# Reordering the first steps of a two-layer kernel: weight loads, products, angle work and value gathers

### What does this kernel compute?

```python
# first layer
c = einsum('bij,bkj->bik', x, weight[adapter_ids])          # condition: one 512x512 adapter per sequence
y = c @ W_base.T + b_base
z = einsum('bth,erh->bter', c, lora_A[active])              # 4 active of 16 experts, rank 8
alpha = softmax(log(prior + 1e-12) + (c @ router_W.T + router_b)[..., active])
x = x + y + 2.0 * sum_e alpha_e * (z_e @ lora_B_e.T)
# second layer: attention over 512 cached keys (16 pages of 32) and 128 new ones
q, k, v = x @ Wq.T, x @ Wk.T, x @ Wv.T                      # 32 query heads, 8 key heads, D = 128
q, k = rope(rmsnorm(q) * q_w, pos), rope(rmsnorm(k) * k_w, pos)   # pos = cache_seqlen + token
o = softmax(mask(q @ [k_cache[pages], k].T / sqrt(128))) @ [v_cache[pages], v]
h = fwht(o @ Wo.T)
s = max(abs(h)) / 448
x = x + (fp8(h / s) @ weight_q.T) * s * scales + bias
```

### What does the change do?

In the first layer ScalarE, not SyncE, asks for the first input and for the first half of the base weights; SyncE asks for the first adapter weights at once, then for the second half of the base weights, then for the second input and adapter. TensorE does the base product of sequence 0 after the condition product of sequence 1, not before. On VectorE the second half of the angle reduction is put behind the low halves of the base weights, and the factors of the table go to the end of step 1; ScalarE takes the sines in step 1 behind the high part of the condition, ahead of the exponential of the router. GpSimd adds the bias to x ahead of the rotary table, in each step.

In attention the wait of SyncE for all odd stores of the scratch input moves from step 0 to step 1. ScalarE copies the new keys' high part ahead of the weights' high part in step 1. GpSimd issues the gather for step 2 at the start of step 1, behind the sum and norm factors for step 2, instead of at the end of step 0; the gather for step 3 goes to the end of step 1, instead of ahead of the probabilities' scaling.

```diff
--- before.py
+++ after.py
@@ -344,12 +344,10 @@
 
                     _, adapters = nc.values_load_multi_w_load_instructions(
                         t["ids"][0:1, B * NPP:B * NPP + 2], engines=[sp.engine], min_val=0, max_val=ADAPTERS - 1)
-                    for u in two:
-                        sp.dma_start(xt[u][:, :], flat(t["xt"][u:u + 1])).then_inc(s_xt[u], 16)
-                        sp.dma_start(wc[u][:, :], flat(t["adapter_w"][bass.ds(adapters[u], 1)])).then_inc(s_wc[u], 16)
-                        if u == 0:
-                            for j in two:
-                                sp.dma_start(w0[:, 2 * j:2 * j + 2, :], t["w0"][:, 2 * j:2 * j + 2, :]).then_inc(s_w0[j], 16)
+                    sp.dma_start(wc[0][:, :], flat(t["adapter_w"][bass.ds(adapters[0], 1)])).then_inc(s_wc[0], 16)
+                    sp.dma_start(w0[:, 2:4, :], t["w0"][:, 2:4, :]).then_inc(s_w0[1], 16)
+                    sp.dma_start(xt[1][:, :], flat(t["xt"][1:2])).then_inc(s_xt[1], 16)
+                    sp.dma_start(wc[1][:, :], flat(t["adapter_w"][bass.ds(adapters[1], 1)])).then_inc(s_wc[1], 16)
                     sp.dma_start(lora_b[:, :], t["lora_b"]).then_inc(s_lora, 16)
                     sp.dma_start(page_i[:, :], t["page_of_row"]).then_inc(s_pages, 16)
                     sp.dma_start(seq_i[:, :], t["seq"]).then_inc(s_seq, 16)
@@ -434,8 +432,6 @@
                     pe.wait_ge(ev["zst_out"], st.past(-3))
                     nc.tensor.transpose(zt_bank[:, 0:S], zs[:, :], ident[:, :]).then_inc(ev["zt_put"], 1)
 
-                if st.fixed and st.value == 1:
-                    base_product()
                 if st.has(-2, B) and not (st.fixed and st.value == 2):
                     adapter_transpose()
                 if st.has(0, B):
@@ -482,7 +478,7 @@
                     first_projections(nc, shared, 1, last_adapter_and_queries).then_inc(ev["proj"], 1)
                 elif st.has(-2, B):
                     adapter_product()
-                if st.has(-1, B) and not last_base and not (st.fixed and st.value == 1):
+                if st.has(-1, B) and not last_base:
                     base_product()
                 if last_base:
 
@@ -506,6 +502,8 @@
             act.dma_start(small[:, :], t["small_rows"].partition_broadcast(128)).then_inc(s_rows, 16)
             act.dma_start(ints[:, :], t["ints"].partition_broadcast(128)).then_inc(s_rows, 16)
             act.dma_start(shared.ids[:, :], t["ids"]).then_inc(s_ids, 16)
+            act.dma_start(xt[0][:, :], flat(t["xt"][0:1])).then_inc(s_xt[0], 16)
+            act.dma_start(w0[:, 0:2, :], t["w0"][:, 0:2, :]).then_inc(s_w0[0], 16)
             for s in shared.by_engine["act"]:
                 act.sem_inc(s, 1)
             act.wait_ge(s_rows, 32)
@@ -559,8 +557,7 @@
                 if st.fixed and st.value == B + 1:
                     table_stores()
                     stores()
-                if st.fixed and st.value == 1:
-                    router_exp()
+                def waves():
                     act.wait_ge(s_sin, 1)
                     nc.scalar.activation(sin[:, :, :], angle[:, :, :], ACT.Sin).then_inc(s_sin, 1)
                     act.wait_ge(s_sin, 3)
@@ -574,7 +571,9 @@
                     nc.scalar.copy(w_hi[:, bass.ds(st.number(lambda v: v * WC), WC)], raw[p][:, :]).then_inc(ev["w_hi_a"], 1)
                 if not (st.fixed and st.value == B + 1):
                     table_stores()
-                if st.has(-1, B) and not (st.fixed and st.value in (1, B)):
+                if st.fixed and st.value == 1:
+                    waves()
+                if st.has(-1, B) and not (st.fixed and st.value == B):
                     router_exp()
                 if st.fixed and st.value == B + 1:
 
@@ -638,6 +637,12 @@
                     nc.gpsimd.tensor_tensor(w_lo[:, at], raw[p][:, :], w_hi[:, at].bitcast(F32),
                                             ALU.subtract).then_inc(ev["w_lo_a"], 1)
                 if st.has(-1, B):
+                    if st.fixed and st.value == 1:
+                        pool.wait_ge(s_wide, 16)
+                    q = st.parity(-1)
+                    pool.wait_ge(s_xn[q], st.loads(-1))
+                    nc.gpsimd.tensor_tensor(xn[q][:, :], xn[q][:, :], bias0, ALU.add).then_inc(ev["xb_out"], 1)
+                if st.has(-1, B):
 
                     if st.fixed and st.value == 1:
                         pool.wait_ge(s_sin, 4)
@@ -651,12 +656,6 @@
                             last = nc.gpsimd.tensor_tensor(table[:, k, j], factor[:, k, j],
                                                            wave[:, bass.ds(b, 1), :].to_broadcast([128, 2, half]), ALU.mult)
                     last.then_inc(ev["rope_out"], 1)
-                if st.has(-1, B):
-                    if st.fixed and st.value == 1:
-                        pool.wait_ge(s_wide, 16)
-                    q = st.parity(-1)
-                    pool.wait_ge(s_xn[q], st.loads(-1))
-                    nc.gpsimd.tensor_tensor(xn[q][:, :], xn[q][:, :], bias0, ALU.add).then_inc(ev["xb_out"], 1)
                 if st.fixed and st.value == B:
 
                     pool.wait_ge(ev["rope_out"], st.past(-1))
@@ -730,6 +729,8 @@
                     chain(nc.vector.scalar_tensor_tensor(out=cos[:, :, :], in0=turns[:, :, :], scalar=-part,
                                                          in1=cos[:, :, :], op0=ALU.mult, op1=ALU.add))
 
+            def sine_rest():
+
                 chain(nc.vector.tensor_scalar(turns[:, :, :], angle[:, :, :], 0.5 / PI, ROUND_INT, ALU.mult, ALU.add))
                 chain(nc.vector.tensor_scalar(turns[:, :, :], turns[:, :, :], -ROUND_INT, None, ALU.add))
                 for part in TWO_PI_PARTS:
@@ -741,6 +742,8 @@
                 nc.vector.tensor_scalar(angle[:, :, :], angle[:, :, :], PI_IN, -PI_IN, ALU.min, ALU.max).then_inc(s_sin, 1)
                 chain(nc.vector.tensor_scalar(turns[:, :, :], cos[:, :, :], PI / 2, PI_IN, ALU.add, ALU.min))
                 nc.vector.tensor_scalar(turns[:, :, :], turns[:, :, :], -PI_IN, None, ALU.max).then_inc(s_sin, 1)
+
+            def factors():
 
                 for k, scale in ((0, SCALE), (1, 1.0)):
                     w1, w2 = (norm_w[:, k * D + lo:k * D + lo + half] for lo in (0, half))
@@ -756,6 +759,7 @@
                 dve.wait_ge(s_w0_hi, c + 1)
                 at = slice(c * L0COLS, (c + 1) * L0COLS)
                 nc.vector.tensor_tensor(w0_lo[:, at], w0[:, c, :], w0_hi[:, at].bitcast(F32), ALU.subtract).then_inc(s_w0_lo, 1)
+            sine_rest()
 
             def body(st):
                 p, q = st.parity(), st.parity(-1)
@@ -785,8 +789,7 @@
                     nc.vector.tensor_tensor(ct_lo[p][:, :], ct_bank[p][:, :], ct_hi[p][:, :].bitcast(F32),
                                             ALU.subtract).then_inc(ev["ct_lo_out"], 1)
 
-                base_first = st.fixed and st.value == 1
-                if st.has(0, B) and not base_first:
+                if st.has(0, B):
                     condition_lo()
                 if st.fixed and st.value == 0:
                     angles_in_range()
@@ -813,8 +816,6 @@
                                                    scalar=rtotal[:, :],
                                                    in1=alpha[:, :].unsqueeze(2).to_broadcast([128, NE, RK]),
                                                    op0=ALU.mult, op1=ALU.mult).then_inc(ev["zs_out"], 1)
-                if base_first:
-                    condition_lo()
                 if last_base:
                     first_sum()
                     dve.wait_ge(ev["kc_hi"], step_done(0))
@@ -840,6 +841,8 @@
                     dve.wait_ge(ev["kn_hi"], step_done(0))
                     nc.vector.tensor_tensor(shared.kt_lo[:, L:KEYS], shared.ring[0][:, 0:S], shared.kt_hi[:, L:KEYS].bitcast(F32),
                                             ALU.subtract).then_inc(ev["kn_lo"], 1)
+                if st.fixed and st.value == 1:
+                    factors()
                 if st.fixed and st.value == 1:
                     dve.wait_ge(s_seq, 16)
                     chain(nc.vector.tensor_copy(seq_of[:, :], seq_i[:, :]))
@@ -939,7 +942,7 @@
                     sp.dma_start(flat(x1b_dram[B - 1:B]), shared.x1b_odd[:, :]).then_inc(shared.s_st[1], 16)
                     sp.dma_start(flat(x1t_dram[B - 1:B]), shared.x1t_odd[:, :].bitcast(F32)).then_inc(shared.s_st[1], 16)
                     sp.dma_start(shared.scales[:, :], t["scales"].partition_broadcast(128)).then_inc(s_scales, 16)
-                if st.fixed and st.value == 0:
+                if st.fixed and st.value == 1:
                     sp.wait_ge(shared.s_st[1], 16 * B)
                 if st.has(0, STEPS) and st.has(2, STEPS):
                     b = st.number(lambda v: (v + 2) & (B - 1))
@@ -1210,18 +1213,24 @@
                     act.wait_ge(s_k[st.parity()], st.loads(0, NPP))
                     act.wait_ge(ev["s_put3"], st.past(-1))
```

(45 more changed lines are left out.)

### What does the profiler show before the change?

The page is one execution under the profiler, slowest core; times in us unless marked ns, Lnnn a source line. Parts: engine busy times, 40 slices in busy tenths (PEclk is TensorE's granted clock), DMA queues, the critical chain, the costliest instruction groups (busy, mean ns, idle before and its releaser), DMA issues.

```text
span 1232.1 us, 30310 instructions
## 1 busy us (share of the span) xinstructions
PE 1191.4 (97%) x7096; PEld 1043.3 (85%) x7096; DVE 974.4 (79%) x2200; ACT 742.5 (60%) x1994; POOL 948.8 (77%) x1115
## 2 busy tenths in 40 slices
PE   6996999999999999999999999999999999999887
PEld 5985888888888888888888888888888888888765
DVE  6555888888888888888888888888888888788657
ACT  3225666666666666666666666666666666666522
POOL 2878888888888778887878888878888887888325
PEclk9999999999999999999999999999999999999999
DMA  7967443444444444444444444444444444442002
GB/s 285 321 228 232 120 115 106 120 123 121 123 111 108 116 125 121 121 117 108 111 125 121 121 117 110 110 125 122 120 117 115 104 125 120 122 117 76 18 18 102
DMA packets 203657, 155.22 MB, mean 126 GB/s; under 512 B 157161, under 2 KB 157290, under 8 KB 202610
## 3 DMA queue, kind: packets, MB, share of 16 engines
q1 hardware_dynamic: 191968, 130.35, 38.2%
q0 software_dynamic: 8192, 16.79, 4.7%
q10 hardware_dynamic: 3474, 7.81, 1.6%
HBM read 144.35 MB, written 10.51 MB: 126 GB/s over the span
## 4 chain that ended last, share of the span: by engine, by line
PE 83%; POOL 3%; DVE 2%; issue 2%; ACT 1%; POOLq 0%; DVEq 0%; ACTq 0%
PE slot L1073 17%; PE ring_pair L1042 11%; PE slot L162 7%; PE slot L160 7%; PE slot L161 7%; PE o_bank L160 6%; PE o_bank L161 6%; PE o_bank L162 6%; PE wo_bank L160 5%; PE wo_bank L162 5%; PE wo_bank L161 5%; PE ring_pair L1116 2%; POOL vraw L186 1%; POOL prob L1370 1%; PE ring_pair L1003 1%
## 5 line engine op out<-in xcount | busy, mean ns | idle before, releaser
L186 POOL DMA_INDIRECT vraw<-in_v_rows,rows x256 | 252.1, 985 | 116.0 <-issue 61.6
L1198 ACT CAST pt_hi<-ring_pair 128x512 fp32r<-128x512 f32 x320 | 187.1, 586 | 190.5 <-PE ring_pair L1042 189.8
L1370 POOL TENSOR_SCALAR prob<-prob,rsum 128x640 f32<-128x640 f32 x256 | 228.6, 909 | 60.4 <-DVE rsum L1487 60.3
L1258 ACT ACTIVATE prob<-score,nbias,rms 128x640 f32<-128x640 f32 x256 | 236.2, 922 | 41.3 <-DVE nbias L1481 41.1
L1409 DVE TENSOR_TENSOR pt_lo<-ring_pair,pt_hi 128x512 fp32r<-128x512 f32 x320 | 218.8, 684 | 48.8 <-ACT pt_hi L1198 48.6
L1477 DVE CUSTOM_DVE_ANT_0 score<-slot,mask 128x640 f32<-128x640 f32 x256 | 208.1, 813 | 1.5 <-ACT prob L1258 1.1
L1042 PE MATMUL ring_pair<-ident,prob 128*128 128x128 f32 x1280 | 191.6, 272 | 0.9 <-POOL prob L1370 0.9
L1042 PEld LDWEIGHTS ring_pair<-ident,prob 128*128 128x128 f32 x1280 | 156.8, 141 | 36.6 <-POOL prob L1370 1.7
L160 PE MATMUL slot<-w_hi,x1ts 128*128 (+1 forms) x512 | 178.3, 348 | 1.2 <-DMA x1ts<-x1t_scratch 1.2
L162 PE MATMUL slot<-w_hi,x1ts 128*128 (+1 forms) x512 | 172.8, 338 | 0.0
L161 PE MATMUL slot<-w_lo,x1ts 128*128 (+1 forms) x512 | 172.7, 337 | 0.0
(11 more groups left out here) (201 smaller groups left out, 2627.9 us busy)
## 6 DMA issues: line engine op xcount, KB each, us to landing
x1ts<-x1t_scratch SPq DMA_DIRECT2D x62, 512.0 KB, 3.8
raw<-in_weights SPq DMA_DIRECT2D x71, 320.0 KB, 2.9
mask<-mask_scratch SPq DMA_DIRECT2D x64, 320.0 KB, 3.3
kraw<-in_k_pages SPq DMA_DIRECT2D x1024, 16.0 KB
rope<-rope_scratch SPq DMA_DIRECT2D x64, 256.0 KB, 2.9
wc<-in_adapter_w SPq DMA_DIRECT2D x8, 1024.0 KB, 7.8
vraw<-in_v_rows,rows POOLq DMA_INDIRECT x256
x1t_scratch<-x1t ACTq DMA_DIRECT2D x5, 512.0 KB, 4.9
```

The costliest lines, as they stand in the source:

```text
L186: nc.gpsimd.indirect_dma_start(vraw[:, c, :], None, t["v_rows"], bass.IndirectOffsetOnAxis(rows[:, c:c + 1], 0)).then_inc(s_v, 16)
L1198: nc.scalar.copy(pt_hi[u][:, :], ring[kt % 2][:, :]).then_inc(ev[f"pt_hi_out{kt}"], 1)
L1258: nc.scalar.activation(prob[i0][:, h, :], score[h % 2][:, :], ACT.Exp, bias=nbias[:, h:h + 1], scale=rms[i0][:, h:h + 1], accum_out=psum_r ...
L1370: last = nc.gpsimd.tensor_scalar(prob[i0][:, h, :], prob[i0][:, h, :], rsum[:, h:h + 1], 1.0, ALU.mult, ALU.mult)
```

### What were the times without the change?

| | |
|---|---|
| time before, median of 3 | 1235.98 us (1234.31 to 1239.93) |
| the profiled execution | 1234.82 us, its span 1232.1 us |
| granted clock over the span | 0.996 |
| PE busy | 1191.4 us, 97% |
| PE weight loads busy | 1043.3 us, 85% |
| DVE busy | 974.4 us, 79% |
| POOL busy | 948.8 us, 77% |
| ACT busy | 742.5 us, 60% |
| first layer / attention boundary | about 97 us |

### What was predicted before the run?

TensorE, 97% busy, was taken to bound the run. First layer 2.6 + 0.3 + 0.6 + 0.5 = 4.0 us, plus attention 1.0, total 5.0: 1236.0 to 1231.0 us, range 1227.0 to 1235.5.

### Did it help?

The kernel needs nearly the same time, 0.34% less.

| | before | after |
|---|---|---|
| time, median of 20 | 1235.62 us (1233.0 to 1239.93) | 1231.61 us (1230.25 to 1234.4) |
| span of the profiled execution | 1232.1 us | 1228.3 us |
| granted clock over the span | 0.996 | 0.996 |
| PE busy | 1191.4 us | 1190.9 us |
| ratio | | 0.9966, 95% interval 0.9957 to 0.9976 |

The kernel is 4.0 us faster, 0.34%. TensorE does the same work and waits less.

A forecast was written before the change was run, and what follows sets the result against it.

The forecast's parts named there:

- The gap: First layer: TensorE's 2.61 us wait for the last low half of the base weights goes, filled by the second condition product; 2.6 us.
- the bias: First layer: adding the bias ahead of the table and the earlier small work take most of the 0.80 us wait; 0.6 us.
- The first load: First layer: adapter weights asked for 0.6 us earlier, but sharing the DMA engines with half of the base weights; gain 0.3 us.
- its case to the other side: Base weights asked for first delay adapter weights about 1.6 us; attention's moved stall is longer, drops the clock; about 1238 us.
- The clock: First layer: unbroken TensorE work may raise the clock sooner; 0.5 us.
- the first layer: Sum of the first layer's four terms, 2.6, 0.3, 0.6 and 0.5 us: a gain of 4.0 us.
- Attention: Attention step 1: the 4.20 us stall vanishes, the rest returns one step later; gain at most 1.8 us, counted as 1.0.

### Why the prediction held, and which of its steps did not

The forecast was 1231.0 us; the kernel took 1231.61 us against 1235.62 us, ratio 0.9966. The forecast gain was 5.0 us and the measured one 4.0 us; the forecast time lies closer than that because it started from 1236.0 us, 0.4 us above the median of 20. Head start and lead mean here how much sooner than before the same event comes.

**The main cause.** The gain is a head start won in the first 30 us. Before, TensorE stood 2.61 us at 15 us, waiting for the low halves of the base weights, and in that trace then ran about 3 us at the 1.2 GHz level. Now it fills the gap with the second condition product. From the two traces, up to the first adapter product (30.42 to 27.09 us, 3.33 us sooner): gap 2.61, base product 1.50 (4.96 to 3.46 us; 1.25 of it is the clock, the rest its overlap with the product ahead of it), the first two condition products 0.30 (5.98 + 3.65 to 9.33 us), third product -0.07, later start of the first product -1.01. The rest of the first layer adds the 0.80 us wait that is gone and 0.2 us more. TensorE is full from there on, so the start of attention moves by 4.30 us. With the first layer's change alone the ratio was 0.9968 (0.9953 to 0.9982); with the attention change alone it was 1.0001 (0.9986 to 1.0016); with TensorE's order alone put back in the changed kernel it was 1.002 (1.0003 to 1.0036). So the gain needs the new order of the products, and the other edits of the first layer without it cost time. Whether the new order alone, without the moved loads, angle work and bias, would give the whole gain was not run.

**The gap and the bias (2.6 and 0.6 us forecast).** The prediction read both terms from waits of TensorE, the full engine: it took the first wait whole and most of the second. Both held: 2.61 and 0.80 us went.

**The first load (forecast +0.3 us): wrong in sign.** The prediction counted on the adapter weights being asked for 0.6 us earlier and thought the sharing of the DMA engines with the base weights the smaller effect; it named a delay of 1.6 us only as its case to the other side. The request came 0.30 us earlier (3.77 to 3.47 us), yet the first product started 1.01 us later (9.04 to 10.05 us). It started at 10.81, 11.11 and 10.85 us in three further kernels with that load order, against 8.87 to 9.04 us in those with the old one. With half of the base weights asked for behind the adapter weights it started at 9.04 us. The 16 DMA engines had no room to spare: from 9 to 11 us they were busy for a share of 0.96 to 1.02 and moved 381 to 407 GB/s, at which the 656 KB of that half take about 1.7 us (an estimate), ahead of or among the 1024 KB of the adapter weights. That half is asked for on ScalarE's queue, the adapter weights on SyncE's: the Trainium skill, page "DMA: Bandwidth & Descriptors", section "Queues, rings and completion order", says that each DMA engine takes turns between the queue rows that have work, packet by packet. The traces agree as far as they can: a request on another queue, 0.9 us earlier, did hold up the adapter weights. What it took at the start was not lost in full: with the load moved back, attention started no sooner (93.95 against 93.31 us, one trace), and the third condition product, which needs a later load of adapter weights, started at 23.47 against 22.84 us.

**The clock (0.5 us forecast): another mechanism, and not a fixed size.** The prediction thought that unbroken work would raise the clock sooner. In the trace of the kernel before the clock had risen ahead of the gap already: the condition product's records last 421 to 551 ns up to 12.8 us and 275 ns in the median from 13.5 us on. What the change saved in that pair was its fall behind the gap, 1.25 us of the base product. The page of the profile before showed 0.9 or more in all slices, and only a stretch of 3 us shows the 0.50. It is not there in each execution: in another trace with the old first layer the clock stayed at 1.00 behind a gap of 3.00 us, and the base product took 3.68 us. So the price of the gap was 3.9 us in one trace, 2.6 idle and 1.25 slow, and the 3.00 us of idle time alone in the other.

**Luck in the sum.** For the first layer 4.0 us were forecast and 4.30 us came in that pair. The load was 1.3 us worse than forecast; the clock (0.75 us), the small wait (0.2 us) and 0.65 us of small terms that the forecast did not have (overlap, the first products run as one, the rest of the layer) made up for it. That the sum came out is luck, the gap itself is not.

**Attention (1.0 us forecast, with at most 1.8): the mechanism held.** The prediction said that the stall of 4.20 us would vanish and come back one step later, because GpSimd's work up to the next norm factors stays the same. It did: the stall of step 1 went, one of 2.72 us came in step 2, and a lead of 8.43 us at ScalarE's copy of the queries in step 1 was 5.10 us in step 4. The net of attention in that pair of traces is 0.8 us (4.30 to 5.10); with the attention change alone it was 0.25 us in the trace and nothing in the time. Between 0 and 1 us is all that can be said. With three of four scalings of GpSimd left out in that window (2.34 us of work gone) the changed kernel's stall fell to 1.13 us and the ratio to 0.9943 (0.9927 to 0.996), while the same scalings left out of the kernel before left a stall of 4.18 us where it was (0.9991, 0.9976 to 1.0007). The interval of the first overlaps that of the whole change (0.9957 to 0.9976), so it is the stall that shows it, not the time. So after the change GpSimd's queue holds what the change could have given; VectorE stands next, since only 1.45 of the 2.34 us showed and GpSimd waited 0.98 us for its reciprocals.

**What stays open.** Single traces of kernels with the new first layer started attention at 93.31, 94.77 and 94.96 us, those with the old one at 96.44, 97.61 and 97.88 us; against the trace of the kernel before the head starts are 2.65 to 4.30 us, and the number and place of low-clock stretches at both ends of the run differed. The medians carry the size of the gain; the split above is that of one pair of traces.

### What carries over to other kernels?

When the full engine waits early in a pipeline, look for an independent product of its own to put into the gap: here the first layer's change with it was worth 4 us by the medians, with a gap of 2.6 us in the trace. The slow clock behind such a gap can add to its price, 1.25 us in one trace and nothing in another, so count the idle time and put the clock into the range. A stall that one in-order engine causes is worth only the slack of that engine's whole queue up to its next use, not the length of the stall (here 0 to 1 us out of 4.2): add up what stands in its queue before and after the move. An order of products, its side work and its loads belong together; here, with the order put back alone, the kernel was slower than before the whole change.

### What did the runs show of the hardware?

The first products of every kernel ran at about half rate while the profile gave the clock as granted. For the condition products of the kernel before, in two stretches (columns: the stretch, its length, PE busy (records), PEld, DVE, ACT, POOL, the granted clock, the DMA share and GB/s):

```profile
9.00:12.80 3.80, 3.76 (x18) 3.79 (x18) 3.63 (x6) 1.91 (x3) 1.28 (x1) 1.00 1.03 420
23.00:29.00 6.00, 6.00 (x56) 6.00 (x56) 1.99 (x3) 2.62 (x5) 1.35 (x1) 1.00 0.30 85
```

That is 209 (3.76 us for 18) against 107 ns (6.00 us for 56) for each record, and the record of the clock is 1.00 for both. The Trainium skill, page "TensorE: Matmul & The Clock Gate", section "Seeing it yourself", warns that the clock's events in a trace are not fully reliable on this chip; the durations here agree with that. Where durations and the granted clock differ, the durations are used here.

A gap did not always bring the low clock. Behind the 2.61 us gap of the kernel before it was 0.50, and behind a gap of 3.00 us in the same first layer it stayed at 1.00. Behind the 2.04 us gap of the kernel with TensorE's order put back the base product ran at 1.00, and behind that kernel's 2.92 us wait it was 0.50 for about 6 us. In step 0 of attention all eight traces have a wait of 1.38 to 1.42 us ahead of the second head's scores; behind it the clock was at 0.50 for 3 to 7 us in four of them, and at 1.00 in the other four. One of each, the changed kernel and the kernel before, where the products right behind took 0.74 and 0.45 us:

```profile
95.81 0.71 PE L1076 MATMUL slot<-kt_hi,ct_hi 128*128 128x320 f32 x2 [1.38 <-ACT front L1248]
```

```profile
100.14 0.56 PE L1073 MATMUL slot<-kt_hi,ct_hi 128*128 128x320 f32 x2 [1.42 <-ACT front L1239]
```

Single traces that differ by one or two microseconds are therefore not enough to price an edit here.
